# A slot-routing stage with its top-k, its negated maximum and its output bias moved to other places

## The diff under test

Four things change in `slots` and in the setting up of its constants. The output bias `b_o` is no longer part of `b_vo`; GpSimd adds it to x in a new step `bias_x`, and VectorE adds the sum to the product. The negated maximum `neg_top` is made by VectorE in `route_mark`, not by ScalarE. In VectorE's step `candidate` and `norm_stats` come ahead of `route_top`. The wait on `top_ready` directly behind `route_top`, and a semaphore increment that nothing waits for, are gone.

```diff
             def slot_values_made():
                 dve.wait_ge(w.filled, 5)
-                nc.vector.tensor_tensor(w.b_vo[:], q_bank[:, 0:D], w.b_o[:], ALU.add).then_inc(w.made, 1)
+                nc.vector.tensor_copy(w.b_vo[:], q_bank[:, 0:D]).then_inc(w.made, 1)
...
+    x_bias = sb("f_x_bias", [128, 2, D])
...
             def exp(at):
-                act.wait_ge(top_ready, at.count(1, 1))
-                nc.scalar.activation(neg_top[:], top[:, :, 0], ACT.Copy, scale=-1.0).then_inc(negtop_ready, 1)
                 act.wait_ge(negtop_ready, at.count(1, 1))
...
             def route_mark(at):
+                dve.wait_ge(top_ready, at.count(1, 1))
+                nc.vector.tensor_scalar(neg_top[:], top[:, :, 0], -1.0, None, ALU.mult).then_inc(negtop_ready, 1)
                 for tt in range(2):
                     ins = nc.vector.match_replace(rest[:, tt, :], top[:, tt, :], logits[:, tt, :], NOT_CHOSEN)
...
             def output(at):
                 dve.wait_ge(out_filled, at.count(1, 1))
+                dve.wait_ge(xb_ready, at.count(1, 1))
                 wait(dve, stored[at.par], at.turn(16, 0))
-                nc.vector.tensor_tensor(y[at.par][:], out_bank[:].rearrange("p (t d) -> p t d", t=2),
-                                        x_sb[:, bass.ds(at.row, 2), :],
+                nc.vector.tensor_tensor(y[at.par][:], out_bank[:].rearrange("p (t d) -> p t d", t=2), x_bias[:],
                                         ALU.add).then_inc(y_ready, 1)
...
                 if norms:
                     norm_moments()
+                if updated.real:
+                    candidate(updated)
                 if routed.real:
                     dve.wait_ge(logit_ready, routed.count(1, 1))
-                    dve.sem_inc(dve_turn, 1)
-                    route_top(routed)
-                    dve.wait_ge(top_ready, routed.count(1, 1))
-                if norms:
+                if at.real and second.real:
                     dve.wait_ge(ln_step, following.count(2, 2))
-                if updated.real:
-                    candidate(updated)
-                if at.real and second.real:
                     norm_stats(second)
                 if routed.real:
+                    route_top(routed)
                     route_mark(routed)
...
+            def bias_x(at):
+                wait(pool, y_ready, at.count(1, 0))
+                nc.gpsimd.tensor_tensor(x_bias[:], x_sb[:, bass.ds(at.row, 2), :],
+                                        w.b_o[:].unsqueeze(1).to_broadcast([128, 2, D]), ALU.add).then_inc(xb_ready, 1)
...
                 if at.back(3).real:
                     old_less_candidate(at.back(3))
+                if at.back(4).real:
+                    bias_x(at.back(4))
```

More of the change, by code:

```diff
@@ L1819, in slots @@
     slot_val = sb("slot_val", [128, D])
+    x_bias = sb("f_x_bias", [128, 2, D])
     y = [sb(f"y{i}", [128, 2, D]) for i in range(2)]
-    set_up, dve_turn = sem("f_set_up"), sem("f_dve_turn")
+    set_up = sem("f_set_up")
     tr_bank, hid_bank, logit_bank, in_bank, gate_bank, new_bank, out_bank = (
@@ L1837, in slots @@
     newT_filled, newT_ready, val_filled, val_ready = s("newT_filled"), s("newT_ready"), s("val_filled"), s("val_ready")
-    out_filled, y_ready = s("out_filled"), s("y_ready")
+    out_filled, xb_ready, y_ready = s("out_filled"), s("xb_ready"), s("y_ready")
     stored = [s(f"stored{i}") for i in range(2)]
```

## What the kernel has to compute

```python
def _forward(x, ...):                       # x is the layer-normalised input
    ...
    h = gelu(ctx @ w1.T + b1, approximate=False)
    route_logits = (h @ w2.T + b2) / (abs(tau) + 0.1)
    topk_vals, topk_idx = top_k(route_logits, 8)
    topk_w = softmax(topk_vals)
    alpha = sum(topk_w[..., None] * one_hot(topk_idx, 64), axis=-2)
    slot_input = einsum('bts,btd->bsd', alpha, x)
    slot_wsum = alpha.sum(axis=1) + 1e-08
    gi = slot_input / slot_wsum[..., None]
    ...
    r = sigmoid(xr + hr); z = sigmoid(xz + hz)
    n = tanh(xn + r * hn)
    h_new = (1.0 - z) * n + z * hs
    slot_values = h_new @ wv.T + bv
    out = einsum('bts,bsd->btd', alpha, slot_values)
    return out @ wo.T + bo
x = x + _forward(layernorm(x), ...)
```

## Where the time went without the edit

| | before |
|---|---|
| median of 3 runs | 1479.24 us (1478.54 to 1480.41) |
| the profiled execution, its time | 1480.41 us |
| its span in the profile | 1478.7 us |
| TensorE busy | 1407.6 us (95%) |
| VectorE busy | 1088.6 us (74%) |
| ScalarE busy | 900.5 us (61%) |
| GpSimd busy | 823.5 us (56%) |
| stretch 1300 to 1400 us: TensorE, VectorE | 99.62 us, 91.75 us |
| the same: ScalarE, GpSimd | 79.97 us, 38.62 us |
| the same: granted clock of TensorE | 1.00 |

### One profiled run, no edit

The page is one execution under the profiler, slowest core; times in us unless marked ns, Lnnn a source line. Parts: engine busy times, 40 slices in busy tenths (PEclk is TensorE's granted clock), DMA queues, the critical chain, the costliest instruction groups (busy, mean ns, idle before and its releaser), DMA issues. The chain is left out here.

```text
span 1478.7 us, 57208 instructions
## 1 busy us (share of the span) xinstructions
PE 1407.6 (95%) x22238; PEld 1064.8 (72%) x22238; DVE 1088.6 (74%) x3025; ACT 900.5 (61%) x1573; POOL 823.5 (56%) x1152
## 2 busy tenths in 40 slices
PE   6999999999999999996999999999999949999997
PEld 4777777777777777774777777777777726766675
DVE  6777777777777777763477777777777748999996
ACT  2555555555555655553667676666667537778774
POOL 3455445554455544554377777877777753333442
PEclk9999999999999999997999999999999969999999
DMA  5500000000000000000300000000000000101111
GB/s 164 156 4 1 0 0 0 0 0 0 0 0 0 0 0 0 1 2 18 109 17 16 20 14 21 14 21 14 21 14 14 3 1 16 37 29 35 35 36 43
DMA packets 31207, 32.40 MB, mean 22 GB/s; under 512 B 3937, under 2 KB 29602, under 8 KB 31138
## 3 DMA queue, kind: packets, MB, share of 16 engines
q1 hardware_dynamic: 31138, 31.46, 6.9%
HBM read 23.06 MB, written 8.39 MB: 21 GB/s over the span
## 5 line engine op out<-in xcount | busy, mean ns | idle before, releaser
L1060 POOL TENSOR_SCALAR_AFFINE_SELECT a_probs_t<-a_probs_t 128x512 f32<-128x512 f32 x256 | 162.4, 669 | 62.2 <-ACT a_probs_t L709 62.2
L1595 DVE TENSOR_REDUCE c_neg_max<-score_banks 128x8 f32<-128x512 f32 (+1 forms) x128 | 116.6, 953 | 82.7 <-PE score_banks L1328 82.7
L1074 POOL TENSOR_TENSOR a_less<-a_attn,a_remote 128x512 f32<-128x512 f32 x32 | 40.8, 1274 | 218.1 <-DVE a_attn L884 218.1
L1736 POOL TENSOR_SCALAR_AFFINE_SELECT c_probs_t<-c_probs_t 128x512 f32<-128x512 f32 x256 | 153.8, 638 | 14.6 <-ACT c_probs_t L1522 13.8
L709 ACT ACTIVATE a_probs_t<-score_banks 128x2048 f32<-128x2048 f32 x64 | 120.2, 1878 | 47.0 <-PE score_banks L554 47.0
L1522 ACT ACTIVATE c_probs_t<-score_banks 128x2048 f32<-128x2048 f32 x64 | 120.3, 1879 | 26.2 <-PE score_banks L1356 26.2
L397 PE MATMUL side_banks<-a_xn_t,a_w_qk 128*128 128x256 f32 x512 | 134.7, 398 | 1.6 <-ACT a_xn_t L654 0.7
L861 DVE TENSOR_REDUCE a_neg_max<-score_banks 128x8 f32<-128x512 f32 (+1 forms) x128 | 116.4, 951 | 5.9 <-PE score_banks L524 5.9
L397 PEld LDWEIGHTS side_banks<-a_xn_t,a_w_qk 128*128 128x128 f32 x512 | 93.2, 197 | 13.0 <-issue 2.3
L2164 POOL TENSOR_TENSOR r_hn<-rz_t,half_hn 128x256 f32<-128x256 f32 x32 | 23.3, 729 | 138.5 <-ACT rz_t L1992 138.5
L664 ACT ACTIVATE a_k_z<-side_banks,a_b_k,row_half 128x256 f32<-128x256 f32 x128 | 61.8, 563 | 53.7 <-PE side_banks L397 53.7
(11 more groups left out here) (264 smaller groups left out, 3901.9 us busy)
## 6 DMA issues: line engine op xcount, KB each, us to landing
x_sb<-in_x SPq DMA_DIRECT2D x32, 256.0 KB, 3.0
ctx_in<-in_ctx SPq DMA_DIRECT2D x32, 256.0 KB, 2.7
out<-y SPq DMA_DIRECT2D x32, 256.0 KB, 2.1
w_ih<-in_ffn_w_ih SPq DMA_DIRECT2D x1, 768.0 KB, 4.8
w_hh<-in_ffn_w_hh SPq DMA_DIRECT2D x1, 768.0 KB, 6.0
a_raw_qk<-in_attn_qk_w SPq DMA_DIRECT2D x1, 512.0 KB, 3.8
a_raw_cross<-in_xattn_qk_w SPq DMA_DIRECT2D x1, 512.0 KB, 4.6
b_ih<-in_ffn_b_ih SPq DMA_DIRECT2D x1, 384.0 KB, 6.6
```

The costliest lines, as they stand in the source:

```text
L1060: nc.gpsimd.affine_select(out=probs, in_=probs, pattern=[[0, 4], [1, 128]], compare_op=ALU.is_ge, fill=0.0, base=-1, channel_multiplier=-1 ...
L1595: ins = nc.vector.tensor_reduce(neg_max[:, tt, :].rearrange("p (i s l) -> p i s l", i=4, s=2)[:, :, :, late], all_scores[:, :, :, 128 * (1 ...
L1736: nc.gpsimd.affine_select(out=heads, in_=heads, pattern=[[0, 4], [1, 128]], compare_op=ALU.is_ge, fill=0.0, base=0, channel_multiplier=-1) ...
```

## Measured

New time over old: 1.0143, so slower.

| | before | after |
|---|---|---|
| median, same chip | 1479.83 us (1478.54 to 1480.72) | 1501.16 us (1499.71 to 1501.81) |
| ratio | | 1.0143 (95% interval 1.0126 to 1.0162) |
| span in the profile | 1478.7 us | 1498.8 us |
| stretch 1300 to 1400 us: TensorE, VectorE busy | 99.62, 91.75 us | 93.19, 90.13 us |
| the same: ScalarE, GpSimd busy | 79.97, 38.62 us | 72.53, 51.30 us |

The change made the kernel 21.3 us slower. The direction was the forecast one; the size was not: 12.5 us were forecast, and the time lies above the range.

What follows compares the result with a forecast made beforehand. The prediction took the last stage's loop, closed through VectorE, as the bound: 0.35 + 0.15 + 0.04 - 0.12 = 0.42 us a pair, 13.4 us over 32 pairs, taken as 12.5. Forecast 1491.7 us, between 1486 and 1498.

Steps and rivals of the forecast that it cites:

- The step that failed: Output bias addition moved to GpSimd, 1.27 us, between `h_n` and the next `r_hn`: said to cost little, GpSimd having over 3 us free.
- The order and `neg_top`: VectorE from `n_in` to the next `rz`: both lengthen this stretch, 0.42 us a pair after the `slot_val` credit.
- 0.35 us for `top` behind `n_in`: The two `top` instructions on VectorE, moved behind `n_in` where nothing hides them: 0.35 us a pair.
- 0.19 us for `neg_top`: `neg_top` moved onto VectorE between `n_in` and `rz`: 0.15 us like `w_sum`, plus 0.04 us waiting on `top`.
- 0.12 us for a wait of `slot_val`: VectorE's idle time before `slot_val` absorbs part of the added work: 0.12 us a pair taken off.
- What was said to close the loop: Last stage: loop closes through VectorE, with `n_in` idle 0.34 us for the way over ScalarE's tanh and two GpSimd products.
- the rival in the prediction: Idle before `n_in` is VectorE's own wait on `top`: 0.34 us back, level or slightly ahead, 1476 us; faster given 0.07.

## Afterwards

### Why the prediction was right in direction and wrong in size

**The main cause.** Moving the output bias to GpSimd made VectorE stand still. VectorE's `f_xn`, a `tensor_scalar` of 128x256 elements from SBUF to SBUF that runs twice a pair, takes 0.41 us alone. In the changed kernel GpSimd's addition into `x_bias` runs from 1255.98 to 1257.25 us, and the `f_xn` instruction that starts at 1256.68 ends only at 1257.41: 0.73 us. The whole change costs 21.3 us. With only the bias moved in the kernel before, the time was 1503.1 us against 1480.6, 22.5 us more; with only the bias moved back in the changed kernel it was 1489.5 us, 8.9 us more; with the same addition moved to a time when VectorE reads PSUM it was 1492.3 us against 1478.8, 13.5 us more, and `f_xn` took its old time.

The Trainium skill, "SBUF — State Buffer", section "Who interferes with whom", gives a mechanism: GpSimd's port pair is VectorE's second one, taken for a whole instruction, by GpSimd or by a VectorE instruction in a 2-port mode or, against a GpSimd instruction that reads SBUF, with two SBUF inputs; whoever comes second blocks. The traces agree: `z_hn`, with two SBUF inputs, took 1.47 us beside the addition and 0.41 without, ending 0.28 us behind it, while `slot_val` and `y`, with one input in PSUM, kept their 0.41 and 0.68 us beside it. `z_hn` and the addition read no tile in common, so it isn't the shared `x_sb` that holds VectorE. For `f_xn` this is argued and not shown: it has one tensor input, so it falls under that sentence only in a 2-port mode, and no run shows in which mode it ran; in the kernel before it took 0.32 us from start to start, `slot_val` with as many elements 0.34. That it is held while the addition runs, and what that costs, is shown.

**The step that failed.** The prediction said of the addition that it costs little, as GpSimd has over 3 us free between its products `h_n` and the next `r_hn`. The free time was there (GpSimd still idles 3.85 us ahead of `r_hn`), and the duration was right (1.27 us forecast, 1.27 measured). But it asked only whether GpSimd had time, not what VectorE would be doing in it. The term was zero and measured 0.31 us a pair in the loop (a period of 8.33 us with the addition, 8.02 without) and 12.4 us in all.

**The order and `neg_top`: right mechanism, term too large.** In the loop, GpSimd's `r_hn_c` releases VectorE's `n_in`, and VectorE then works on to the next `rz`. The prediction added 0.35 us for `top` behind `n_in`, 0.19 us for `neg_top`, took off 0.12 us for a wait of `slot_val`, and got 0.42 us a pair, 12.5 us in all. Without the moved bias the period grew by 0.27 us (8.02 against 7.75), and the time by 8.9 us. By the traces: `top` with its gap 0.37 us; `neg_top` 0.24 us from its start to that of the next instruction; the wait at `slot_val` gave back 0.18 us, and `n_in` came 0.16 us earlier against `rz` (3.00 us instead of 3.16). 0.37 + 0.24 - 0.18 - 0.16 = 0.27. The last of these is what the sum lacked; the prediction had it only in its rival, and there as 0.34 us. With the new order alone, `neg_top` left on ScalarE, the time was 1486.9 us against 1478.8. `neg_top` took 0.33 us because it fell into `h_n`; in the first pairs, with no `h_n` running, it took 0.17, near the 0.15 forecast.

**What was said to close the loop.** The prediction put the loop on `n_in`'s wait for `r_hn_c`, 0.34 us idle. Part of that was VectorE's own: with its two waits on own results moved behind `n_in` in the kernel before, the instruction came 0.16 us earlier. Yet that kernel took 1480.4 us, as before (1480.6), since `slot_val` then waited longer for TensorE, 5.1 us in the stretch 1200 to 1400 us instead of 2.6. The two ways were nearly level, and TensorE's, from `alpha` over `f_xn_t` to `slot_val`, was the longer one. So the rival in the prediction, that the idle time before `n_in` is VectorE's own wait, was half true of the trace and worth nothing by itself; it could not carry the time to the other side. Nor did its own numbers: 0.42 - 0.34 is still 0.08 us a pair on the slow side, and the step from there to 1476 us had no number.

**Parts don't add.** The bias alone cost 22.5 us, the order with `neg_top` alone 8.9 us, and both together 21.3 us. With the addition in place the loop of the changed kernel runs from `n_in` over `n_out` and `h_n` to the end of the addition and the first `f_xn`, and what VectorE does meanwhile is hidden: with `neg_top` taken off VectorE the time stayed at 1501.7 us.

**The end of the program.** The 31 periods between the 32 `rz` account for 18.1 of the 20.1 us by which the spans differ, and the start of the stage took off 0.9 us. Behind the last `rz` 2.9 us came on top. One held `z_hn` gives 1.05 us of it (1.47 against 0.42). The last two groups of four matmuls took 2.07 us instead of 1.13, which gives 1.88 us; the granted clock was 0.51 in that stretch (1.2 GHz) and 1.00 (2.4 GHz) in the kernel before. In the loop ahead of it TensorE's idle time had grown from 0.4 to 6.8 us in 100 us. The kernel with only the new order showed the same 2.08 us, though the idle times between its last groups are those of the kernel before (0.63, 0.99, 0.71, 0.47 and 0.52 us); what differs is the loop ahead, with TensorE idle 1.6 us in 100. In all six kernels with a longer period the very last group took 2.07 or 2.08 us; in the kernel before and in the one with only the waits moved, whose period is as before, it took 1.13 us. That the idle time in the loop brings the clock down is an inference from this; no run changes it alone.

### What to carry to other kernels

Before work goes to GpSimd, lay its time beside VectorE's: what counts is not only whether GpSimd is free but what VectorE runs then. Here GpSimd held `tensor_scalar` from SBUF to SBUF (`f_xn`, `neg_top`) and `scalar_tensor_tensor` with two inputs in SBUF (`z_hn`) until it ended. It did not hold what reads PSUM (`slot_val`, `y`), nor `MATCH_REPLACE8`, which reads and writes SBUF only. So put the addition beside VectorE's reads of PSUM, with a second buffer if need be. And where two ways through a loop are nearly level, a wait that ends last by a few tenths of a microsecond is worth less than it shows: look for the next one behind it.

### What the runs showed of the hardware that was not expected

- A GpSimd addition of 128x512 f32 (1.27 us) held VectorE's `tensor_scalar` from SBUF to SBUF until its end, in three kernels alike (the changed one, the one before with only the bias moved, the changed one with `neg_top` on ScalarE): the pair of `f_xn` ended 0.48, 0.48 and 0.47 us behind it, whether it took 1.05, 1.67 or 1.17 us. The profile shows the hold as a longer duration of VectorE's instruction, not as idle time.
- Even a VectorE instruction on two elements is held: `neg_top` took 0.17 us alone and 0.33 us where GpSimd's `h_n` ran, and ended 0.03 us behind it. `MATCH_REPLACE8` on 128x64 elements was not: 0.21 us alone, 0.20 us inside the addition.
- VectorE's waits on its own results in front of an instruction cost 0.16 us in the start of that instruction, though `top` had ended 0.34 us and `f_moments` 0.69 us ahead of it; moving them closed the gap between `r_hn_c` and `n_in` from 0.20 to 0.04 us.
